# A pre-LayerNorm transformer layer on one NeuronCore: the order of the early steps on four engines, and one added wait on GpSimd

## The chip, the cores and the metric

One NeuronCore of one Trainium2 chip runs the whole kernel. The metric is device microseconds (us) of one execution; the figure given for a kernel is the median of its runs. Engines are named as in the profile: PE is TensorE (PEld its weight loads), DVE is VectorE, ACT is ScalarE, POOL is GpSimd, SP is SyncE, which here only issues DMAs.

## The reference

The input is x of 4 batches, 256 positions and 256 channels, all in float32.

```python
x = x + attention(layernorm(x))
x = x + ffn(layernorm(x))
# attention: q, k, v = h @ Wq.T, h @ Wk.T, h @ Wv.T; rotary q and k; 16 heads of 16
#   mem_out  = linear attention with features elu(.) + 1
#   attn     = softmax(q k^T / 4) v
#   combined = sigmoid(gate) * mem_out + (1 - sigmoid(gate)) * attn;  result combined @ Wo.T
# ffn: hidden = silu(h @ W1.T) * (h @ W3.T)   (1024 wide)
#   hidden = fwht(hidden)   (Walsh-Hadamard transform over the 1024);  result hidden @ W2.T
```

## The kernel before

Five instruction streams are written out by hand, one for each engine, and each engine runs its own in order; semaphores tie them together. There is no scheduler: the order of calls near the end of each engine's function is the order on the chip. The four batches are pipelined by these lists.

To keep float32 accuracy at the speed of the fp32r type, most operands are split in two: ACT rounds a tile to its high part (`_hi`), DVE or POOL subtracts it from the original to get the low part (`_lo`), and PE adds three products (hi·hi, hi·lo, lo·hi).

The Hadamard transform is folded into w2: `hadamard(u, k, low)` (L1320 to L1337) is four matmuls that transform a quarter of w2, the high part or the low one, into a PSUM bank that the exponentials later use as well (`exp_bank` for u = 0 and 1). ACT empties such a bank with `evac_hadamard(u)` (L448) when all parts of u are in.

For attention, q and k of a batch are projected (`project_qk`), rotated on DVE or POOL (`rope_product` L842; sums at L847 on DVE for batch 0, L672 on POOL later; the result is `roped`), split into `part_hi` (ACT, `split_parts`, L357) and `part_lo` (DVE `first_low_part`, L852, for batch 0), and copied by DMA into `q_stack` and `k_stack`, where the parts of a head lie on adjacent rows, so that one matmul adds all the products of a score. The stacks come in two halves of 8 heads (the index c of these functions). The DMAs of the first k half are issued by ACT (`load_first_k`, L471), the rest by SP (`load_stacks`, L296).

`score(n)` (L1189, two matmuls for one head) writes one of two score banks in turn, so `score(n)` waits for `row_maximum(n-2)` on DVE (L831). The maxima go back into q_stack by DMA, `shifted(n)` (L1208) computes the scores again less their maximum, transposed, and `exp_head(n)` on ACT (L405) takes the exponential. `score(0)` waits for six DMAs of the first half.

Beside this, `early_negative_part(0)` (DVE, L856), `exp_elu(0)` (ACT, L371) and `features(0)` (DVE, L863) make the elu features of batch 0, one after the other; on DVE `features(0)` stands ahead of `row_maximum(0)`. `keep_clock(n)` (L1342) is n 128x512 products of zeros that nobody reads, each shown as two matmuls.

On POOL, `w2_raw_low(k)` (L709, four subtractions in all) makes the low parts of w2, and `wide_low` (L702, eight subtractions) those of w1 and w3, which wait for ACT's `split_wide(0)` and `split_wide(1)` (L446). In ACT's list these two stand behind `exp_elu(0)` and `evac_hadamard(0)`. Between the `wide_low` calls POOL makes the rotary sums of batch 1 (L672), for which ACT's `split_parts(1, 0)` waits, which stands ahead of `exp_head(0)`.

Of the kernel before, what the change touches and what calls it, by code (L numbers as in the profile page):

```python
# [88 lines left out]
def build(nc, x, wqT, wkT, wvT, woT, gate, w1T, w3T, w2T, const, out):  # L89
    with ExitStack() as ctx:  # L90
# [110 lines left out]
        def hT_bank(b):  # L201
            return pv_bank if b == 1 else misc_bank[0]
# [30 lines left out]
        def stack_count(b):  # L233
            return 16 * (6 + 7 * b)
# [99 lines left out]
        def _(act):  # L334
# [11 lines left out]
            def evac_hT(b):  # L346
                act.wait_ge(hT_ps, b + 1)
                if b >= 1:
                    act.wait_ge(qk_ps, DC * b)
                    act.wait_ge(v_ps, b)  # L350
                act.activation(hT_hi[:], hT_bank(b)[:], ACT.Copy).then_inc(hT_hi_s, 1)

            def split_parts(b, c):
                act.wait_ge(rope_sum, DC * b + c + 1)
                if b >= 1:
                    act.wait_ge(stack_in[c], stack_count(b - 1))
                act.activation(part_hi[:, c], roped[:, c], ACT.Copy).then_inc(part_hi_s, 1)  # L357

            def evac_v(b):
                act.wait_ge(v_ps, b + 1)  # L360
                if b < 2:
                    act.wait_ge(v_const, 4)
                else:
                    act.wait_ge(pv_group, NG * (b - 1))
                    act.wait_ge(mem_ps, b - 1)
                act.activation(v_strips[b % 2][:, :, :, 0:HD],
                               v_bank[b][:].rearrange("p t (h e) -> p t h e", e=HD), ACT.Copy).then_inc(v_sb, 1)

            def exp_elu(b):
                act.wait_ge(neg_s, b + 1)  # L370
                act.activation(elu, elu, ACT.Exp).then_inc(elu_s, 1)  # L371
# [91 lines left out]
            def split_w2_raw(k):  # L463
                act.wait_ge(w2_in, 16)
                act.activation(w2_hi[:, k:FC:2, :], w2_in_raw[:, k:FC:2, :], ACT.Copy).then_inc(w2r_hi_s, 1)

            def load_first_k():
                act.wait_ge(stack_zero, 2)
                for src, ready, s in ((part_hi, part_hi_s, 0), (part_hi, part_hi_s, 1), (part_lo, part_lo_s, 2)):
                    act.wait_ge(ready, 1)  # L470
                    act.dma_start(k_stack[ROW_AT[s]:P:ROW_STEP, 0:HH, :].bitcast(F32),  # L471
                                  src[:, 0, 1, :].bitcast(F32)).then_inc(stack_in[0], 16)
# [6 lines left out]
            for k in range(0, 2):  # L479
                split_w2_raw(k)  # L480
            split_parts(0, 0)
            load_first_k()
            evac_v(0)
            split_parts(0, 1)
            evac_hT(1)
            exp_elu(0)
            split_wide(0)
            evac_hadamard(0)
# [165 lines left out]
        def _(pool):  # L654
# [3 lines left out]
            def ln_power(n):  # L658

                if n == 0:  # L660
                    pool.wait_ge(mhalf_set, 1)
                pool.wait_ge(ln_ve, n + 1)
                if n >= 1:
                    pool.wait_ge(ln_xn, TT * n)
                pool.tensor_tensor(rstd[:], var_eps[:], mhalf[:], ALU.pow).then_inc(ln_rstd, 1)
# [39 lines left out]
            def w2_raw_low(k):  # L705
                pool.wait_ge(w2r_hi_s, k + 1)
                for a in range(2):
                    chunks = slice(4 * a + k, 4 * a + 4, 2)
                    pool.tensor_tensor(w2_lo[:, chunks, :], w2_in_raw[:, chunks, :], w2_hi[:, chunks, :].bitcast(F32),  # L709
                                       ALU.subtract).then_inc(w2r_lo_s, 1)  # L710
# [7 lines left out]
            pool.memset(k_stack[:].bitcast(F32), 1.0).then_inc(stack_zero, 1)  # L718
            pool.memset(zeros[:], 0.0).then_inc(zeros_set, 1)
            ln_power(1)  # L720
            for k in range(0, 2):
                w2_raw_low(k)
            for k in range(0, 2):
# [53 lines left out]
        def _(dve):  # L777
# [72 lines left out]
            def first_low_part(c):  # L850
                dve.wait_ge(part_hi_s, c + 1)
                dve.tensor_tensor(part_lo[:, c], roped[:, c], part_hi[:, c].bitcast(F32), ALU.subtract).then_inc(part_lo_s, 1)  # L852

            def early_negative_part(b):
                dve.wait_ge(rope_sum, DC * (b + 1))
                dve.tensor_scalar(elu, roped[:], 0.0, None, ALU.min).then_inc(neg_s, 1)  # L856

            def features(b):

                dve.wait_ge(elu_s, b + 1)  # L860
                if b >= 1:
                    dve.wait_ge(lin_ps, 2 * b)
                dve.scalar_tensor_tensor(out=feat[:].rearrange("p c m n -> p (c m n)"),  # L863
                                         in0=roped[:].rearrange("p c m n -> p (c m n)"), scalar=1.0,
                                         in1=elu.rearrange("p c m n -> p (c m n)"),
                                         op0=ALU.add, op1=ALU.max).then_inc(feat_s, 1)
# [106 lines left out]
            rope_product(0, 3)  # L973
            first_low_part(0)
            first_rope_sum(1)
            early_negative_part(0)
            low_hT(1)
            first_low_part(1)
            features(0)
            for k in range(0, 8):  # L980
                row_maximum(k)
# [140 lines left out]
        def _(pe):  # L1122
# [3 lines left out]
            def claim(bank):  # L1126
                if bank.name in free:
                    pe.wait_ge(*free[bank.name])
                return bank
# [38 lines left out]
            def project_v(b, tt):  # L1168
                pe.wait_ge(hT_hi_s, b + 1)
                pe.wait_ge(hT_lo_s, b + 1)  # L1170
                if b == 0:
                    pe.wait_ge(wqkv_hi_s, 3)
                    pe.wait_ge(wqkv_lo_s, 3)
                bank = claim(v_bank[b]) if tt == 0 else v_bank[b]
                rows = slice(tt * P, tt * P + P)
                for k in range(DC):
                    mm = three(bank[:, tt, :], (hT_hi[:, k, rows], hT_lo[:, k, rows]),
                               (wqkv_hi[:, 2, k, :], wqkv_lo[:, 2, k, :]), k == 0, k == DC - 1)
                if tt == TT - 1:
                    mm.then_inc(v_ps, 1)  # L1180
                free[bank.name] = (v_sb, b + 1)

            def score(n):
                b, h = divmod(n, NH)
                if h % HH == 0:
                    pe.wait_ge(stack_in[h // HH], stack_count(b))
                bank = claim(score_bank[n % 2])
                for tt in range(TT):
                    mm = pe.matmul(bank[:, tt, :], q_stack[:, h, tt * P:tt * P + P], k_stack[:, h, :],  # L1189
                                   start=True, stop=True)  # L1190
                mm.then_inc(score_ps, 1)
                free[bank.name] = (rowmax_s, n + 1)
# [127 lines left out]
            def hadamard(u, k, low):  # L1320
                if low:
                    pe.wait_ge(w2r_lo_s, 2 * k + 2)
                else:
                    pe.wait_ge(had_r_s, 1)
                    pe.wait_ge(w2r_hi_s, k + 1)
                first = k == 0 and not low
                bank = claim(had_bank[u]) if first else had_bank[u]
                part = w2_lo if low else w2_hi
                for a in range(2):
                    for b in range(2):  # L1330
                        flip = (a & u // 2) ^ (b & u % 2)
                        mm = pe.matmul(bank[:, k, :], had_r[:, flip, :], part[:, 4 * a + 2 * b + k, :],
                                       start=(first and a == 0 and b == 0), stop=(low and a == 1 and b == 1), skip_group_check=True)
                if k == 1 and low:
                    mm.then_inc(had_ps, 1)
                free[bank.name] = (had_sb, u + 1)


            def keep_clock(count):
                zero = mem[:].rearrange("p c h e -> p (c h e)")  # L1340
                for _ in range(count):
                    pe.matmul(score_bank[0][:], zero[:, 0:P], zero, start=True, stop=True)  # L1342
# [10 lines left out]
                for u in range(2):  # L1353
                    hadamard(u, k, False)
            transpose_rows(1)
            keep_clock(2)
            hadamard(0, 0, True)
            hadamard(1, 0, True)
            hadamard(2, 0, False)
            hadamard(2, 1, False)  # L1360
            project_v(1, 0)
            score(0)
            hadamard(0, 1, True)
            score(1)
            hadamard(1, 1, True)
            score(2)
            project_v(1, 1)
            for k in range(3, 5):
                score(k)
            project_qk(1, 0)  # L1370
            score(5)
            project_qk(1, 1)
            for k in range(6, 8):
                score(k)
            transpose_features(0)
            project_qk(1, 2)
            score(8)
# [306 lines left out]
```

## Time and profile before

| what | us |
|---|---|
| median of three runs | 187.69 |
| the runs | 186.14, 187.69, 187.72 |
| the profiled execution | 187.91 |
| its span, first to last instruction | 186.1 |
| PE busy (95% of the span) | 176.3 |
| DVE busy (81%) | 150.1 |
| ACT busy (52%) | 97.4 |
| POOL busy (47%) | 87.0 |

The profiled execution took 1.8 us outside its span. The durations used below all come from it. Busy shares are means over the whole span; the change touches only the first quarter, which has to be read by itself.

### The profile page before, as it was taken

What the parts mean: (1) busy time and instruction counts of PE and PEld (TensorE: products, weight loads), DVE (VectorE), ACT (ScalarE), POOL (GpSimd) and SP (SyncE); (2) the same over time, 40 slices, a digit from 0 to 9 for tenths busy, and PEclk for the clock granted to TensorE, in tenths of its full rate; (3) what the DMA queues carried; (4) which work ended last, traced back from release to release, by engine and by line L of the source; (5) the groups of instructions that cost most, each with busy time, mean ns of one, the idle gap of its engine ahead of it and who ended that gap; (6) DMA issues with size and microseconds to landing.
All of it is one profiled execution on the core that took longest, in us unless ns stands there. A gap on an engine that the chain in (4) does not pass through costs nothing.

```text
span 186.1 us, 4047 instructions
## 1 busy us (share of the span) xinstructions
PE 176.3 (95%) x1462; PEld 156.9 (84%) x1462; DVE 150.1 (81%) x319; ACT 97.4 (52%) x195; POOL 87.0 (47%) x83
## 2 busy tenths in 40 slices
PE   6995999987999999999999999999999999999993
PEld 3494799965976898799799989979979998999992
DVE  7699789999999999898798889879866389845451
ACT  3541782784386667656275537655443682233260
POOL 8659069991686222951456507142230332413352
PEclk9999699999999999999999999999999999999999
DMA  5997450605105004200600321023000010000001
GB/s 158 323 393 273 117 135 1 173 4 146 32 4 149 27 0 104 79 4 4 170 2 4 100 80 48 12 77 103 0 4 0 4 56 5 0 4 28 30 0 56
DMA packets 12767, 13.53 MB, mean 73 GB/s; under 512 B 1516, under 2 KB 11980, under 8 KB 12748
## 3 DMA queue, kind: packets, MB, share of 16 engines
q1 hardware_dynamic: 11356, 12.10, 21.5%
q10 hardware_dynamic: 1392, 1.19, 2.3%
q8 instruction: 11, 0.18, 0.4%
q14 instruction: 8, 0.07, 0.1%
HBM read 5.71 MB, written 1.05 MB: 36 GB/s over the span
## 4 chain that ended last, share of the span: by engine, by line
PE 77%; SPq 7%; DVE 5%; DMA 5%; issue 3%; ACT 1%; POOL 1%; DVEq 0%; POOLq 0%; ACTq 0%
PE score_bank L1289 10%; PE exp_bank L1208 8%; PE score_bank L1189 8%; PE down_bank L1311 8%; SPq L296 5%; PE pv_bank L1223 5%; PE exp_bank L1289 5%; PE score_bank L1293 5%; DMA k_stack<-part_lo 5%; PE score_bank L1342 4%; PE down_bank L1315 4%; PE pv_bank L1267 3%; PE misc_bank L1255 3%; PE exp_bank L1293 2%; PE misc_bank L1160 2%
## 5 line engine op out<-in xcount | busy, mean ns | idle before, releaser
L690 POOL TENSOR_TENSOR hid_lo<-wide_raw,hid_hi 128x256 fp32r<-128x256 f32 x32 | 23.7, 748 | 59.8 <-ACT hid_hi L435 59.8
L831 DVE TENSOR_REDUCE rowmax_pad<-score_bank 128x2 f32<-128x512 f32 x64 | 42.5, 685 | 7.4 <-PE score_bank L1189 6.7
L405 ACT ACTIVATE prob<-exp_bank 128x512 f32<-128x512 f32 x48 | 27.2, 598 | 9.4 <-PE exp_bank L1208 7.9
L1189 PE MATMUL score_bank<-k_stack,q_stack 128*128 128x256 f32 x128 | 25.5, 293 | 0.6 <-DMA k_stack<-part_lo 0.3
L1208 PE MATMUL exp_bank<-q_stack,k_stack 128*128 128x256 f32 x128 | 25.3, 296 | 0.2 <-ACT prob L405 0.2
L1189 PEld LDWEIGHTS score_bank<-k_stack,q_stack 128*128 128x128 f32 x128 | 19.2, 189 | 2.3 <-DMA k_stack<-part_lo 1.2
L1289 PE MATMUL score_bank<-h2T_hi,w_hi 128*128 128x256 f32 x80 | 21.1, 287 | 0.0
L435 ACT ACTIVATE hid_hi<-wide_raw 128x256 fp32r<-128x256 f32 x32 | 13.0, 414 | 14.4 <-DVE wide_raw L945 7.0
L1289 PE MATMUL score_bank<-h2T_hi,w_lo 128*128 128x256 f32 x80 | 20.5, 279 | 0.0
L1208 PEld LDWEIGHTS exp_bank<-q_stack,k_stack 128*128 128x128 f32 x128 | 19.1, 189 | 1.7 <-issue 0.8
L1311 PE MATMUL down_bank<-w_hi,hid_hi 128*128 128x256 f32 x64 | 17.0, 288 | 0.0
L1311 PE MATMUL down_bank<-w_lo,hid_hi 128*128 128x256 f32 x64 | 16.4, 279 | 0.0
L1293 PE MATMUL score_bank<-h2T_lo,w_hi 128*128 128x256 f32 x80 | 15.8, 279 | 0.0
L1289 PEld LDWEIGHTS score_bank<-h2T_hi,w_hi 128*128 128x128 f32 x80 | 15.1, 189 | 0.5 <-issue 0.4
L1289 PEld LDWEIGHTS score_bank<-h2T_hi,w_lo 128*128 128x128 f32 x80 | 15.1, 189 | 0.1
L702 POOL TENSOR_TENSOR w_lo<-wide_raw,w_hi 128x512 fp32r<-128x512 f32 x8 | 10.1, 1286 | 6.2 <-ACT w_hi L446 6.2
L1315 PE MATMUL down_bank<-w_hi,hid_lo 128*128 128x256 f32 x64 | 12.7, 279 | 0.0
L1289 PE MATMUL exp_bank<-h2T_hi,w_hi 128*128 128x256 f32 x48 | 12.5, 283 | 0.0
L1289 PE MATMUL exp_bank<-h2T_hi,w_lo 128*128 128x256 f32 x48 | 12.2, 279 | 0.0
L1293 PEld LDWEIGHTS score_bank<-h2T_lo,w_hi 128*128 128x128 f32 x80 | 12.2, 188 | 0.0
L1311 PEld LDWEIGHTS down_bank<-w_lo,hid_hi 128*128 128x128 f32 x64 | 12.1, 189 | 0.1
L1311 PEld LDWEIGHTS down_bank<-w_hi,hid_hi 128*128 128x128 f32 x64 | 12.1, 189 | 0.1
(147 smaller groups left out, 451.9 us busy)
## 6 DMA issues: line engine op xcount, KB each, us to landing
q_stack<-part_hi SPq DMA_DIRECT2D x16, 128.0 KB
k_stack<-part_hi SPq DMA_DIRECT2D x14, 128.0 KB
xs<-in_x SPq DMA_DIRECT2D x4, 256.0 KB, 3.1
prob<-in_w2T SPq DMA_DIRECT2D x1, 1024.0 KB, 9.3
wide_raw<-in_w1T SPq DMA_DIRECT2D x1, 1024.0 KB, 11.3
wide_raw<-in_w3T SPq DMA_DIRECT2D x1, 1024.0 KB, 12.6
q_stack<-part_lo SPq DMA_DIRECT2D x8, 128.0 KB
out_y<-xs SPq DMA_DIRECT2D x8, 128.0 KB, 1.8
```

Source lines behind the costliest of these rows:

```text
L296: sp.dma_start((q_stack, k_stack)[m][ROW_AT[s]:P:ROW_STEP, HH * c:HH * c + HH, :].bitcast(F32), src[:, c, m, :].bitcast(F32)).then_inc(sta ...
L405: act.activation(prob_of(n), exp_bank[n % 2][:], ACT.Exp, scale=SCALE).then_inc(prob_s, 1)
L435: act.activation(hid_hi[:, n % 3, :], ffn_work[n % 3], ACT.Copy).then_inc(hid_hi_s, 1)
L690: pool.tensor_tensor(hid_lo[:, n % 3, :], ffn_work[n % 3], hid_hi[:, n % 3, :].bitcast(F32), ALU.subtract).then_inc(hid_lo_s, 1)
L702: pool.tensor_tensor(w13_lo[:, m, k, cols], wide_raw[:, m, k, cols], w13_hi[:, m, k, cols].bitcast(F32), ALU.subtract).then_inc((w1_lo_s, ...
L831: dve.tensor_reduce(rowmax[g % 2][:, h, :], score_bank[n % 2][:], AX.X, ALU.max).then_inc(rowmax_s, 1)
L1189: mm = pe.matmul(bank[:, tt, :], q_stack[:, h, tt * P:tt * P + P], k_stack[:, h, :], start=True, stop=True)
L1208: mm = pe.matmul(bank[:, tt, :], k_stack[:, h, tt * P:tt * P + P], q_stack[:, h, :], start=True, stop=True)
L1289: pe.matmul(bank[:, m, :], w[:, m, k, cols], h2T_hi[:, k, :], start=(k == 0 and w is w13_hi), stop=False)
L1293: mm = pe.matmul(bank[:, m, :], w13_hi[:, m, k, cols], h2T_lo[:, k, :], start=False, stop=(k == DC - 1))
L1311: pe.matmul(bank[:, tt, :], hid_hi[:, n % 3, tt * P:tt * P + P], w[:, c, :], start=(c == 0 and tt == 0 and w is w2_hi), stop=False, skip_g ...
L1315: mm = pe.matmul(bank[:, tt, :], hid_lo[:, n % 3, tt * P:tt * P + P], w2_hi[:, c, :], start=False, stop=(c == FC - 1), skip_group_check=True)
```

## The change

It changes no operation's size. ACT turns `evac_hT(1)` (the high part of the transposed rows of batch 1) out ahead of the k DMAs, and splits the second half of q and k ahead of `evac_v(0)`. POOL waits for the first `part_lo` before its four w2 subtractions. DVE makes the elu's negative part after the second low part and not before. PE does both v projections of batch 1 and the high pieces of Hadamard quarter 2 first, then the first two scores, then the low pieces of quarters 0 and 1 between later scores; `keep_clock` has one more product.

```diff
@@ ScalarE @@
             split_parts(0, 0)
+            evac_hT(1)
             load_first_k()
+            split_parts(0, 1)
             evac_v(0)
-            split_parts(0, 1)
-            evac_hT(1)
             exp_elu(0)
             split_wide(0)
             evac_hadamard(0)
@@ GpSimd @@
             ln_power(1)
+            pool.wait_ge(part_lo_s, 1)
             for k in range(0, 2):
                 w2_raw_low(k)
@@ VectorE @@
             first_rope_sum(1)
-            early_negative_part(0)
             low_hT(1)
             first_low_part(1)
+            early_negative_part(0)
             features(0)
@@ TensorE @@
             transpose_rows(1)
-            keep_clock(2)
+            keep_clock(3)
+            project_v(1, 0)
+            project_v(1, 1)
+            hadamard(2, 0, False)
+            hadamard(2, 1, False)
+            score(0)
+            score(1)
             hadamard(0, 0, True)
             hadamard(1, 0, True)
-            hadamard(2, 0, False)
-            hadamard(2, 1, False)
-            project_v(1, 0)
-            score(0)
+            score(2)
             hadamard(0, 1, True)
-            score(1)
+            score(3)
             hadamard(1, 1, True)
-            score(2)
-            project_v(1, 1)
-            for k in range(3, 5):
-                score(k)
+            score(4)
             project_qk(1, 0)
```

The first place is ACT's stream from the split of w2 to the first split of w1 (`w_hi<-wide_raw`); `hT_hi<-pv_bank` is `evac_hT(1)`, and the second `part_hi<-roped` is `split_parts(0, 1)`.

```order
 L465 ACTIVATE w_hi<-prob 128x4x256 x2
 L357 ACTIVATE part_hi<-roped 128x512
+L351 ACTIVATE hT_hi<-pv_bank 128x512
 L471 DMA k_stack<-part_hi 16x8x256 x2
 L471 DMA k_stack<-part_lo 16x8x256
+L357 ACTIVATE part_hi<-roped 128x512
 L366 ACTIVATE v_strips<-down_bank 128x32x16
-L357 ACTIVATE part_hi<-roped 128x512
-L351 ACTIVATE hT_hi<-pv_bank 128x512
 L371 ACTIVATE prod<-prod 128x1024
 L446 ACTIVATE w_hi<-wide_raw 128x2048
```

The three k DMAs now stand behind the batch 1 rows, and the second split behind these DMAs alone.

The second place is PE's stream from the low Hadamard products of quarters 0 and 1 (`exp_bank<-w_lo,had_r`) to the second score, before:

```order
L1332 MATMUL exp_bank<-w_lo,had_r 128x256 x8
L1332 MATMUL down_bank<-w_hi,had_r 128x256 x8
L1133 MATMUL misc_bank<-wqkv_hi,hT_hi 128x256
L1134 MATMUL misc_bank<-wqkv_lo,hT_hi 128x256
L1135 MATMUL misc_bank<-wqkv_hi,hT_lo 128x256
L1133 MATMUL misc_bank<-wqkv_hi,hT_hi 128x256
L1134 MATMUL misc_bank<-wqkv_lo,hT_hi 128x256
L1135 MATMUL misc_bank<-wqkv_hi,hT_lo 128x256
L1189 MATMUL score_bank<-k_stack,q_stack 128x256 x2
L1332 MATMUL exp_bank<-w_lo,had_r 128x256 x4
L1189 MATMUL score_bank<-k_stack,q_stack 128x256 x2
```

And the same place now, behind the two v projections of batch 1 (its lines are one higher, since one line was added above):

```order
L1333 MATMUL down_bank<-w_hi,had_r 128x256 x8
L1190 MATMUL score_bank<-k_stack,q_stack 128x256 x4
L1333 MATMUL exp_bank<-w_lo,had_r 128x256 x8
L1190 MATMUL score_bank<-k_stack,q_stack 128x256 x2
L1333 MATMUL exp_bank<-w_lo,had_r 128x256 x4
L1190 MATMUL score_bank<-k_stack,q_stack 128x256 x2
```

Scores 0 and 1 moved ahead of the eight low products, and `hadamard(0, 1, True)`, the last part of quarter 0, moved from behind score 0 to behind score 2.

The third place is DVE's stream around the first row maxima, now: `prod<-roped` is `early_negative_part(0)`, which stood directly behind the second `roped<-prod` before.

```order
L853 TENSOR_TENSOR part_lo<-roped,part_hi 128x512
L848 TENSOR_TENSOR roped<-prod 128x512
L821 TENSOR_TENSOR hT_lo<-pv_bank,hT_hi 128x512
L853 TENSOR_TENSOR part_lo<-roped,part_hi 128x512
L857 TENSOR_SCALAR prod<-roped 128x1024
L864 SCALAR_TENSOR_TENSOR feat<-roped,prod 128x1024
L832 TENSOR_REDUCE rowmax_pad<-score_bank 128x2 x8
```

The negative part moved behind the second low part; `features` and the row maxima follow it as before.

## Rows read from the trace of the kernel before

**Rows 1.** Busy time by stretch: the engines' columns, then granted clock, DMA share, GB/s.

```profile
15.40:18.80 3.40, 1.17 (x6) 0.88 (x7) 3.40 (x4) 0.28 (x1) 3.30 (x3) 1.00 0.71 214
18.90:22.20 3.30, 3.30 (x10) 2.08 (x9) 2.28 (x5) 2.27 (x4) 0.00 (x0) 0.50 0.34 91
22.30:48.00 25.70, 23.88 (x202) 21.43 (x202) 24.39 (x42) 16.20 (x26) 17.36 (x14) 1.00 0.35 96
48.00:186.00 138.00, 134.01 (x1182) 123.22 (x1181) 107.72 (x244) 72.10 (x156) 55.23 (x55) 1.00 0.14 39
```

**Rows 2.** Timeline of DVE: start us, us taken, instruction, idle time before.

```profile
6.01 0.74 DVE L815 TENSOR_SCALAR xn<-xs,mv,rstd 128x256 f32<-128x256 f32 x2 [0.88 <-POOL rstd L665]
...
13.22 1.80 DVE L847 TENSOR_TENSOR roped<-prod 128x512 f32<-128x512 f32 x1
14.94 2.63 DVE L815 TENSOR_SCALAR xn<-xs,mv,rstd 128x256 f32<-128x256 f32 x2
...
18.10 1.15 DVE L852 TENSOR_TENSOR part_lo<-roped,part_hi 128x512 fp32r<-128x512 f32 x1
19.17 0.68 DVE L847 TENSOR_TENSOR roped<-prod 128x512 f32<-128x512 f32 x1
19.89 0.69 DVE L856 TENSOR_SCALAR prod<-roped 128x1024 f32<-128x1024 f32 x1
...
22.77 1.22 DVE L863 SCALAR_TENSOR_TENSOR feat<-roped,prod 128x1024 f32<-128x1024 f32 x1
24.50 2.10 DVE L831 TENSOR_REDUCE rowmax_pad<-score_bank 128x2 f32<-128x512 f32 x3 [0.51 <-PE score_bank L1189]
```

**Rows 3.** Timeline of POOL.

```profile
13.18 5.53 POOL L709 TENSOR_TENSOR w_lo<-prob,w_hi 128x512 fp32r<-128x512 f32 x4 [1.23 <-ACT w_hi L465]
...
27.45 5.02 POOL L702 TENSOR_TENSOR w_lo<-wide_raw,w_hi 128x512 fp32r<-128x512 f32 x4 [0.55 <-ACT w_hi L446]
32.60 1.29 POOL L672 TENSOR_TENSOR roped<-prod 128x512 f32<-128x512 f32 x1
```

**Rows 4.** Timeline of ACT; ACTq rows are its DMA issues.

```profile
15.05 0.63 ACT L357 ACTIVATE part_hi<-roped 128x512 fp32r<-128x512 f32 x1 [1.00 <-DVE roped L847]
15.77 1.28 ACTq L471 DMA_DIRECT2D k_stack<-part_hi  x2
19.28 0.54 ACTq L471 DMA_DIRECT2D k_stack<-part_lo  x1
...
21.42 1.06 ACT L371 ACTIVATE prod<-prod 128x1024 f32<-128x1024 f32 x1
22.37 1.91 ACT L446 ACTIVATE w_hi<-wide_raw 128x2048 fp32r<-128x2048 f32 x1
24.97 0.60 ACT L453 ACTIVATE att<-exp_bank 128x512 f32<-128x512 f32 x1 [0.69 <-PE exp_bank L1332]
25.46 1.91 ACT L446 ACTIVATE w_hi<-wide_raw 128x2048 fp32r<-128x2048 f32 x1
...
34.69 2.51 ACT L405 ACTIVATE prob<-exp_bank 128x512 f32<-128x512 f32 x4
...
39.36 0.60 ACT L385 ACTIVATE wide_raw<-misc_bank 128x512 f32<-128x512 f32 x1 [0.70 <-PE misc_bank L1255]
```

**Rows 5.** Timeline of PE.

```profile
7.35 1.02 PE L1342 MATMUL score_bank<-mem 128*128 128x512 f32 x2
...
17.63 0.66 PE L1146 MATMUL pv_bank<-cst,xn 128*128 128x128 f32 x4 [2.26 <-DVE xn L815]
...
22.41 1.11 PE L1332 MATMUL down_bank<-w_hi,had_r 128*128 128x256 f32 x8
...
24.30 0.63 PE L1332 MATMUL exp_bank<-w_lo,had_r 128*128 128x256 f32 x4
```

**Rows 6.** The chain of work that ended last, in order of time, ahead of batch 1's scores.

```profile
39.88 0.81 SPq L288
...
43.95 3.75 DMA k_stack<-part_lo
```

More of the change, by code:

```diff
@@ L1372, in _ @@
             project_qk(1, 1)
-            for k in range(6, 8):
-                score(k)
+            score(6)
+            score(7)
             transpose_features(0)
```

## Prediction

> **What bounds the kernel now.** I read the busy time by stretch first [rows 1]. From 48 us to the end PE is busy 134.0 of 138.0 us: it is the bound there, the change touches nothing in it, and what is early or late at 48 us stays so to the end. The time that could be had lies ahead. From 15.4 to 18.8 PE is busy 1.17 of 3.40 us, and from 18.9 to 22.2 it is busy all the time at a granted clock of 0.50, 1.2 GHz in place of 2.4: it had just waited 2.26 us [rows 5], and for 3.3 us it does half the work, so about 1.7 us more are lost. The reader is to see the same moment on DVE: the timeline of DVE [rows 2] holds a rope sum of 1.80 us that takes 0.68 at 19.17, a pair of xn that takes 2.63 after 0.74 at 6.01, and a part_lo of 1.15. In just these the four w2 passes of POOL run, 13.18 to 18.71 [rows 3]. PE waited for that xn. Then the timeline of ACT [rows 4]: what stands behind what there decides my forecast. Last, in the chain of waits [rows 6], a DMA queue starts batch 1's second life at 39.88, when the eighth shifted score is through, and its last DMA takes until 47.70.
>
> **The wait on POOL: the first parts come early.** Without w2 passes beside them, DVE's three steps lose 1.12 (1.80 to 0.68), 1.89 (2.63 to 0.74) and 0.47 (1.15 to 0.68) us, 3.5 in all [rows 2]. Worked forward from 13.22: sum done at 13.9, xn at 14.6, the last rope product (0.55 from xn's end, 17.57, to part_lo's start, 18.10) at 15.2, first part_lo at 15.8 where it was 19.25. The rows of batch 1 are turned when PE has done its Hadamard pieces, at 15.37 (17.63 less 2.26), in 0.66: 16.0 and not 18.3 [rows 5]. So the 2.26 us go, and with them I take the half clock from 18.9.
>
> **What is queued behind that wait.** POOL's four passes now start at about 15.9 and last 5.5 us [rows 3], to 21.4; as the second rope sum (15.7 to 16.4) is already on, perhaps to 21.9. POOL itself is late for nothing: its next work waits for ACT. Hadamard's low pieces need the passes, and they too come later now. But DVE now meets those passes in the second half: the second part_lo and the negative part, which ran alone at 19.89 in 0.69 [rows 2].
>
> The four w2 passes took 5.53 us beside DVE's blocked work, four of the same size at 27.45 only 5.02 [rows 3]: POOL loses too, some 0.5 us. The Trainium skill's page "SBUF — State Buffer", section "SBUF: two separate sides", says that VectorE and GpSimd take a shared pair of ports for a whole instruction, and that the one that comes second waits in full. By that rule the passes end at 21.9; were only DVE held up, at 21.4. The two ends below differ by this.
>
> **ACT's order.** Turning the rows out takes ACT from 16.0 to 16.6. Only then come the three DMA issues for k, 1.28 + 0.54 [rows 4], with the gaps to 18.5, and behind them the second split, 0.63, to 19.2. The second part_lo therefore comes to DVE in the middle of POOL's third pass, which ends at 19.7 to 20.1, and is done at 20.25 to 20.7. Next is POOL's fourth pass, to 21.5 to 21.9, and only behind it the negative part, done at 22.05 to 22.5; before it was done at 20.58. exp_elu (1.06) follows to 23.15 to 23.6, where it ended at 22.48 [rows 4]; features (1.22) to 24.35 to 24.8, where they ended at 23.99 [rows 2]. The first row maximum stands behind features on DVE. It started at 24.50. So it starts between 0.15 us sooner and 0.3 later: none of the 3.4 us of lead reaches it.
>
> **PE.** Turned rows to 16.0; keep_clock(3) is six matmuls of some 0.43 to 0.51 [rows 5], to 18.6 to 19.1; twelve v products at 0.12 (the pitch within a full-clock group: 1.11 for eight with the tail) 1.4; eight Hadamard pieces about 1.0: score 0 at 21.0 to 21.5; before, the first row maximum was still waiting for it up to 24.50 [rows 2], so it comes some 3 us sooner. Its last DMA is issued at 18.5; even by the longest landing shown, 3.75 from the start of an issue [rows 6], it is there at 21.7. Scores 0 and 1 and the eight low pieces take 1.5: PE is through at 22.5 to 23.2. Score 2 (two matmuls, 0.24 at the same pitch) waits for the first maximum, 0.69, to 25.1 to 25.5: PE stands for 2 to 3 us. At 17.63 a wait of 2.26 was followed by the half clock [rows 1, 5]; I take it that it is here too.
>
> **What the late maximum holds up.** The last piece of quarter 0 now stands behind score 2: 0.24 + 0.63 [rows 5], to 25.95 to 26.4 at full clock. evac_hadamard(0) was at 24.97 to 25.57; it ends at 26.55 to 27.0, and split_wide(1) right behind it [rows 4], so both are 1.0 to 1.45 late. POOL's third wide pass was already waiting for that split, 0.55 us [rows 3], then has no gap up to the rope sum at 32.60, whose result ACT splits ahead of exp_head(0), 34.69. All of these are 1.0 to 1.45 late. At half clock the piece is later by another 0.3 to 0.7, and PE, which is due for all the work up to the row-maximum transposition, by up to 1.7, with the exponentials 1.75 late. ACT then has 0.70 us in hand: at 39.36 it was waiting for PE [rows 4]. So the eighth shifted score, and the stack load behind it, are late by 0.3 to 0.75 at full clock, and by up to 1.05 at half clock on PE's way (1.75 less 0.70) and 1.45 on POOL's (1.45 + 0.7 less 0.70). I take 1.1, near the middle of the half-clock values (0.6 to 1.45), above it a little since PE and POOL are late together.
>
> The other edits: the extra keep_clock product (0.9 us) and the earlier v products lie in time in which PE would stand anyway; without that cover the product costs its 0.9. evac_v(0) moves behind two other steps but ends at 19.7, ahead of the Hadamard piece that claims its bank at about 20.5.
>
> The sum is made on the profiled execution: 187.91 (186.1 of span and 1.8 around it) plus 1.1 is 189.0. That run lies 0.22 over the median of those shown, so for a median I predict 187.69 + 1.1 = 188.8.
>
> **The rivals.**
> - The clock holds at 2.4 GHz through the new wait. For it: the wait may be as short as 1.9 us and PE runs dense before it. Against: 2.26 us did it once. Then +0.3 to +0.75: 188.2.
> - The slack of 0.70 isn't there. The lateness of POOL's rope sum reaches memory and lin as well, since PE runs through one list, and ACT finds lin no sooner. Then the whole 1.75 to 2.15 stays: 189.7. It decides once PE's own work reaches read_memory late; against it, PE's pieces ahead of that are then long done.
> - DVE gets between the passes: the second split comes at 18.8 and not 19.2, part_lo slips in ahead of the third pass and the negative part ahead of the fourth. This is one pass, 1.2 us, less: first maximum at 23.6, 0.9 sooner than before. The late Hadamard piece holds POOL to its old times, so between -0.9 and 0: 187.2. It needs ACT's three issues to take 0.4 us less than in rows 4.
> - The lead is carried: features are not late, as neither pass blocks them, and PE's scores, some 3 us early, pull the rest along: 187.7 - 2.9 = 184.8, faster. For it: PE is the bound of what follows [rows 1]. Against it: features stand first on DVE, and they end the chain just worked out; only a cheap negative part and a first maximum below 22.5 would do it.
>
> **How the numbers follow.** Forecast 0.38, clock holds 0.27, slack gone 0.15, DVE between the passes 0.12, lead carried 0.08. A measurement of this kernel can tell about 1% from no change, 1.88 us: under 185.8 is faster, over 189.6 slower. Faster: the carried lead 0.08 and 0.03 of the case between the passes, 0.11. Slower: most of the case without slack, 0.13, and 0.08 from the upper side of the forecast, 0.21. The rest, 0.68, is within 1%. The range reaches down to 186.8, into the case between the passes, and up to 190.0, over the case without slack; it leaves out the carried lead and a little on each side. The runs before alone spread from 186.1 to 187.7, which the range takes in on the low side only in part.
>
> **What would show it.** Right: part_lo near 15.8 and the turned rows near 16.0; the second part_lo and the negative part longer than 1 us, with w2 passes beside them; exp_elu ending past 22.5; the first row maximum at 24.3 to 24.8 behind features; PE waiting about 2 to 3 us ahead of the third score, and a granted clock of 0.50 soon after; split_wide(1) and the rope sum on POOL a microsecond or more later than 25.46 and 32.60. Wrong: a first maximum below 23.5, no wait on PE there, or exp_head(0) at 34.7 or sooner.

## The result: no slower, a little faster at best

| kernel | median, us (runs) | ratio to the kernel before, 95% interval |
|---|---|---|
| before, beside the changed kernel | 187.41 (20) | |
| changed | 186.31 (20) | 0.9946 [0.9924, 0.9968] |
| before, beside two later measurements | 187.17 and 187.20 (23 each) | |
| changed, two later measurements | 187.28 and 186.62 (12 each) | 1.0000 [0.9969, 1.0032], 0.9974 [0.9945, 1.0003] |

The medians are over all runs, the ratios over those within 1.5% of the fastest of their kernel. 188.8 was forecast, slower by 1.1. The first measurement has the change about 1 us faster, the later two 0 and 0.5 us. The profiled execution took 185.04 us with a span of 183.2. One profile against one is coarse here: the start of the program alone, up to the first rope sum on DVE, ends between 13.0 and 14.5 us in the profiles below, as the first loads land. So I compare places by their distance from that first rope sum (13.13 in the changed kernel, 13.22 in the one before).

The timeline of DVE in the changed kernel, beside [rows 2]:

```profile
13.13 0.68 DVE L848 TENSOR_TENSOR roped<-prod 128x512 f32<-128x512 f32 x1
13.73 0.73 DVE L816 TENSOR_SCALAR xn<-xs,mv,rstd 128x256 f32<-128x256 f32 x2
...
14.97 0.68 DVE L853 TENSOR_TENSOR part_lo<-roped,part_hi 128x512 fp32r<-128x512 f32 x1
...
18.18 1.01 DVE L853 TENSOR_TENSOR part_lo<-roped,part_hi 128x512 fp32r<-128x512 f32 x1 [1.32 <-ACT part_hi L357]
19.11 1.79 DVE L857 TENSOR_SCALAR prod<-roped 128x1024 f32<-128x1024 f32 x1
22.03 1.23 DVE L864 SCALAR_TENSOR_TENSOR feat<-roped,prod 128x1024 f32<-128x1024 f32 x1 [1.13 <-ACT prod L371]
23.17 3.38 DVE L832 TENSOR_REDUCE rowmax_pad<-score_bank 128x2 f32<-128x512 f32 x5
```

The stalls of the first half are gone, and the first part_lo is written at 15.65, 3.6 us sooner. In the second half part_lo and the negative part are longer, as forecast, but part_lo comes at 18.18 and not at 19.2, and the first row maximum stands at 10.04 us behind the rope sum where it was 11.28.

The timeline of POOL, beside [rows 3]; the four passes take 6.31 us, three of them some 1.7 and one 1.29, so each of DVE's blocked steps costs a pass some 0.4:

```profile
15.74 6.31 POOL L709 TENSOR_TENSOR w_lo<-prob,w_hi 128x512 fp32r<-128x512 f32 x4 [3.90 <-DVE part_lo L853]
...
27.40 5.02 POOL L702 TENSOR_TENSOR w_lo<-wide_raw,w_hi 128x512 fp32r<-128x512 f32 x4 [0.99 <-ACT w_hi L446]
32.38 1.27 POOL L672 TENSOR_TENSOR roped<-prod 128x512 f32<-128x512 f32 x1
```

The timeline of ACT, beside [rows 4]:

```profile
15.47 0.60 ACT L351 ACTIVATE hT_hi<-pv_bank 128x512 fp32r<-128x512 f32 x1 [0.99 <-PE pv_bank L1147]
15.53 1.29 ACTq L471 DMA_DIRECT2D k_stack<-part_hi  x2
16.86 0.61 ACTq L471 DMA_DIRECT2D k_stack<-part_lo  x1
17.52 0.63 ACT L357 ACTIVATE part_hi<-roped 128x512 fp32r<-128x512 f32 x1 [1.45 <-issue]
...
20.93 1.06 ACT L371 ACTIVATE prod<-prod 128x1024 f32<-128x1024 f32 x1 [2.30 <-DVE prod L857]
...
25.41 1.90 ACT L446 ACTIVATE w_hi<-wide_raw 128x2048 fp32r<-128x2048 f32 x1
```

This is the row to look at: the first DMA issue begins at 15.53, while the turned rows (15.47 to 16.07) are still being written. The issue stands behind that instruction in the program, but waits only for its own semaphores.

Busy time by stretch, beside [rows 1]: PE is busy throughout from 15.4 to 21.9, then waits 2.0 us for the first row maximum, and the granted clock holds at 1.00 in all of it.

```profile
15.40:18.80 3.40, 3.40 (x16) 1.97 (x15) 2.08 (x4) 1.71 (x3) 3.06 (x3) 1.00 0.91 257
18.90:21.90 3.00, 3.00 (x25) 2.72 (x23) 2.00 (x2) 0.97 (x1) 3.00 (x2) 1.00 0.58 145
21.90:23.90 2.00, 0.01 (x1) 0.00 (x0) 1.87 (x3) 1.89 (x2) 0.19 (x2) 1.00 0.66 181
24.00:48.00 24.00, 22.61 (x191) 20.33 (x192) 22.20 (x43) 14.17 (x25) 18.55 (x16) 1.00 0.24 70
```

The timeline of PE: the third score with its wait, the turned rows of batch 2, and batch 1's first score.

```profile
23.91 0.51 PE L1190 MATMUL score_bank<-k_stack,q_stack 128*128 128x256 f32 x2 [2.00 <-DVE rowmax_pad L832]
...
41.11 0.66 PE L1147 MATMUL misc_bank<-cst,xn 128*128 128x128 f32 x4 [0.94 <-DVE xn L816]
...
45.96 0.74 PE L1190 MATMUL score_bank<-k_stack,q_stack 128*128 128x256 f32 x4
```

The lead of 1.24 us at the first row maximum is 1.65 us at the turned rows of batch 2 (27.98 us behind the rope sum; before 29.63). In this profile it arrives in full at batch 1's first score, 32.83 us behind the rope sum where the kernel before has 47.75 less 13.22, 34.53: 1.70 us. But that score needs the stack DMAs, and they start only 0.9 us sooner (25.77 for 26.66). In the changed kernel's two later profiles (experiments 10 and 14) PE waits for them; in the third:

```profile
47.03 0.74 PE L1190 MATMUL score_bank<-k_stack,q_stack 128*128 128x256 f32 x4 [0.72 <-DMA k_stack<-part_lo]
```

That is 33.44 us behind its rope sum (13.59): 1.1 us of the lead are left. Over the whole span PE waits under 0.2, 1.2 and 1.3 us for stack DMAs in the three profiles, whose executions took 185.04, 187.86 and 187.27.

One thing about the kernel before has to be known to read all this: its profile shows the rarer case. For its runs beside the experiments, and for all runs of the other kernels, the mean granted clock of the execution is known. It is 0.988 to 0.991 in each of the five profiled executions with a stretch at half clock between 18 and 30 us, the kernel before among them (0.991), and 0.997 to 1.000 in the twelve without one. By this mark the clock fell in 21 of 98 executions of the kernel before, and these are 0.8 us longer (medians 187.82 and 186.99). In the changed kernel it fell in 9 of 44, 1.9 us longer (188.24 and 186.36). So the half clock of [rows 1] is not in the median of the kernel before, and its going can be only a small part of any gain there.

### The profile page after: what moved, and what is told of

It reads as the page before. It is cut to its first block, busy times and chain, and to the rows that moved or that the text cites. A ratio compares the mean times of both kernels' runs of the same rounds, so it can differ in the third digit from the quotient of the medians.

```text
span 183.2 us, 4052 instructions
## 1 busy us (share of the span) xinstructions
PE 174.6 (95%) x1464; PEld 156.1 (85%) x1464; DVE 146.3 (80%) x319; ACT 97.3 (53%) x195; POOL 87.5 (48%) x83
## 4 chain that ended last, share of the span: by engine, by line
PE 79%; POOL 5%; ACT 3%; DVE 3%; issue 3%; SPq 2%; DMA 1%; ACTq 1%; DVEq 0%; POOLq 0%
PE score_bank L1290 10%; PE exp_bank L1209 8%; PE down_bank L1312 8%; PE pv_bank L1224 7%; PE score_bank L1190 7%; PE exp_bank L1290 6%; PE score_bank L1294 5%; PE pv_bank L1268 4%; PE down_bank L1316 4%; POOL w_lo L702 4%; PE misc_bank L1256 3%; PE exp_bank L1294 3%; PE score_bank L1343 3%; PE misc_bank L1161 2%; SPq L296 2%
## 5 line engine op out<-in xcount | busy, mean ns | idle before, releaser
L690 POOL TENSOR_TENSOR hid_lo<-wide_raw,hid_hi 128x256 fp32r<-128x256 f32 x32 | 23.6, 745 | 59.2 <-ACT hid_hi L435 59.2
L1190 PEld LDWEIGHTS score_bank<-k_stack,q_stack 128*128 128x128 f32 x128 | 19.2, 189 | 3.2 <-DVE rowmax_pad L832 2.2
L1294 PE MATMUL score_bank<-h2T_lo,w_hi 128*128 128x256 f32 x80 | 15.8, 279 | 0.0
L1224 PE MATMUL pv_bank<-prob,v_strips 128*32 128x256 f32 x192 | 12.0, 382 | 0.0
```

The source lines that it names most:

```text
L690: pool.tensor_tensor(hid_lo[:, n % 3, :], ffn_work[n % 3], hid_hi[:, n % 3, :].bitcast(F32), ALU.subtract).then_inc(hid_lo_s, 1)
L1224: mm = pe.matmul(bank[STRIP * j:STRIP * j + STRIP, g % 2, :], v_strips[b % 2][:, tt, h, :], prob_of(NH * b + h)[:, tt, :], start=(tt == 0) ...
L1294: mm = pe.matmul(bank[:, m, :], w13_hi[:, m, k, cols], h2T_lo[:, k, :], start=False, stop=(k == DC - 1))
```

## The experiments

Unless another base is named, each edit is made to the changed kernel. Two theories stood against each other at first: A, what counts is when ACT's second split ends, as that sets where DVE's second part_lo and negative part fall between POOL's passes; B, what counts is the half clock that went. What is said below of the clock of executions without a profile goes by the mean granted clock, as above.

**1. The k DMAs held until the turned rows are written**, which is what the prediction had taken for granted.

```diff
             evac_hT(1)
+            act.wait_ge(hT_hi_s, 2)
             load_first_k()
```

> The changed kernel, with one wait more: ACT issues the three k DMAs only when the turned rows of batch 1 are written, as the prediction had taken for granted. Theory A (the second split on ACT, and with it the place of DVE's second part_lo and negative part between POOL's passes, decides): the DMA issues run from 16.1 to 18.0, the second split ends at 18.7, part_lo falls behind POOL's third pass, the negative part behind the fourth, the first row maximum starts at 24.4 to 24.8 and not at 23.2; about 1 us slower than the changed kernel, 187.3, ratio to the kernel before 0.998 to 1.003. Rival theory B (the gain is the half clock that is gone, whatever comes early): no difference from the changed kernel, ratio 0.994, as long as the granted clock stays at 1.00.

Measured: 189.28, 1.0109 [1.0061, 1.0157], slower, and more so than expected. Its timeline of ACT, then of DVE (first rope sum 14.00):

```profile
16.34 0.60 ACT L351 ACTIVATE hT_hi<-pv_bank 128x512 fp32r<-128x512 f32 x1 [0.99 <-PE pv_bank L1148]
16.96 1.34 ACTq L471 DMA_DIRECT2D k_stack<-part_hi  x2
18.34 0.62 ACTq L471 DMA_DIRECT2D k_stack<-part_lo  x1
19.01 0.63 ACT L357 ACTIVATE part_hi<-roped 128x512 fp32r<-128x512 f32 x1 [2.07 <-issue]
```

```profile
19.67 1.62 DVE L854 TENSOR_TENSOR part_lo<-roped,part_hi 128x512 fp32r<-128x512 f32 x1 [1.95 <-ACT part_hi L357]
21.22 1.78 DVE L858 TENSOR_SCALAR prod<-roped 128x1024 f32<-128x1024 f32 x1
24.13 1.23 DVE L865 SCALAR_TENSOR_TENSOR feat<-roped,prod 128x1024 f32<-128x1024 f32 x1 [1.12 <-ACT prod L371]
25.27 1.28 DVE L833 TENSOR_REDUCE rowmax_pad<-score_bank 128x2 f32<-128x512 f32 x2
```

The second part_lo now waits out most of a pass (1.62 for 1.01), and the first maximum is 11.27 us behind the rope sum; the prediction had 11.1 to 11.6. One wait of 0.6 us on ACT turns the change from no loss into a loss. The clock fell too, in five of the six executions, so A and B were not yet apart.

**2. ACT's old order.**

```diff
             split_parts(0, 0)
-            evac_hT(1)
             load_first_k()
-            split_parts(0, 1)
             evac_v(0)
+            split_parts(0, 1)
+            evac_hT(1)
```

> The changed kernel with ACT's old order: k DMAs first, then evac_v(0), the second split, and the rows of batch 1 last. Theory A: the rows come at 18.1, hT_lo on DVE ahead of the second part_lo at 18.8, so part_lo again meets POOL's third pass and the negative part its fourth; first row maximum at 24.2 to 24.8, 187.2, ratio 0.997 to 1.002. Theory B: PE's v products start 1 to 1.3 us later but ahead of its wait, no half clock, ratio 0.994 to 0.996.

Measured: 189.42, 1.0115 [1.0072, 1.0158]. The rows come at 18.23, hT_lo pushes part_lo behind the third pass (19.46, 1.54 us), the first maximum is at 11.25, and the clock falls, after a wait on PE of 2.05 us. It fell in all six executions. Both theories had it too fast, by 1 to 2%: neither expected a half clock here.

**3. Without POOL's wait**, and **4. the kernel before with POOL's wait alone.**

```diff
             ln_power(1)
-            pool.wait_ge(part_lo_s, 1)
             for k in range(0, 2):
                 w2_raw_low(k)
```

> The changed kernel without POOL's wait for the first part_lo; the orders of ACT, DVE and PE stay. Both theories: the w2 passes are back at 13 us, the rope sum, xn and part_lo take 1.8, 2.6 and 1.15 us again, PE waits 2 us and the clock falls to 0.50. Theory A: the second part_lo and the negative part then meet no pass, first row maximum at 24.0 to 24.5, time near the kernel before, ratio 0.997 to 1.003. Theory B: all of the gain is gone and more, since the v products and the first scores run at half clock: ratio 1.000 to 1.008.

> The kernel before with POOL's wait alone; all other orders as before. Theory A: the negative part meets the first pass and is done near 18.0, exp_elu at 19.2, features at 21.6, the first score near 21.2 to 21.7, so the first row maximum is at 21.7 to 22.5, earlier than in the changed kernel (23.2); the last low piece of quarter 0 waits for POOL's fourth pass, to 22.6, and the second w1/w3 split starts near 23.1 in place of 25.4. About 2 us faster than the kernel before, ratio 0.987 to 0.991. Theory B: no PE wait at 15.4 and no half clock, the same gain as the changed kernel, ratio 0.994.

Measured: 187.46, 1.0008 [0.9974, 1.0041] without the wait, and 187.46, 1.0018 [0.9984, 1.0051] with the wait alone. Neither end of the change shows a gain by itself. In the profile of experiment 3 the first rope sum happened to start (13.40) just ahead of POOL's first pass (13.41) and took 0.68; the clock stayed, against both theories, as it did in 9 of the 12 executions. The ratio lies in both theories' ranges. Experiment 4 is a plain miss of theory A: PE's old order puts the low Hadamard pieces ahead of the first score, and they must now wait for POOL's passes. Its timeline of PE, and its busy time by stretch:

```profile
20.39 1.38 PE L1333 MATMUL exp_bank<-w_lo,had_r 128*128 128x256 f32 x8 [1.85 <-POOL w_lo L709]
21.57 1.91 PE L1333 MATMUL down_bank<-w_hi,had_r 128*128 128x256 f32 x8
...
24.56 0.46 PE L1190 MATMUL score_bank<-k_stack,q_stack 128*128 128x256 f32 x2
```

```profile
18.60:20.30 1.70, 0.00 (x0) 0.00 (x0) 1.38 (x3) 1.70 (x3) 1.70 (x2) 1.00 1.14 210
21.30:24.60 3.30, 3.30 (x18) 3.30 (x17) 1.82 (x1) 0.94 (x1) 3.30 (x3) 0.50 0.67 161
```

PE waits 1.85 us and the clock falls to 0.50, as it did in 8 of the 12 executions. The first score comes 10.16 us behind the rope sum (14.40), only 0.7 sooner than before (10.85). With PE's old order the wait on POOL gained nothing.

**5 to 7. Taking away PE's new wait.** In 5 the first two row maxima stand ahead of features, in 6 the last piece of quarter 0 ahead of score 2, in 7 both.

```diff
+            row_maximum(0)
+            row_maximum(1)
             features(0)
-            for k in range(0, 8):
+            for k in range(2, 8):
                 row_maximum(k)
```

```diff
+            hadamard(0, 1, True)
             score(2)
-            hadamard(0, 1, True)
             score(3)
```

> The changed kernel with row maxima 0 and 1 ahead of features on DVE. Theory A (features, behind exp_elu, hold back the first row maximum and through score 2 PE and the last low piece of quarter 0): first maximum near 21.0 to 21.7, the wait of 2.0 us on PE ahead of score 2 gone, the third maximum at 23.4 to 23.8 in place of 24.45, the second split of w1/w3 at 24.3 in place of 25.4; about 1 us faster than the changed kernel, ratio to the kernel before 0.986 to 0.991. Rival theory B (what the change gave was the half clock alone, which is gone already): no further gain, 0.993 to 0.996.

> The changed kernel with the last low piece of quarter 0 ahead of score 2. Theory A: the piece runs when POOL's fourth pass is done, near 22.1, ScalarE's second split of w1/w3 moves from 25.4 to 24.3 and POOL's third wide pass from 27.4 to 26.4; the first row maximum stays at 23.2, and DVE's rope products, which the rope sum on POOL needs too, stay: 0 to 0.4 us faster than the changed kernel, ratio 0.992 to 0.995. Theory B: the same as the changed kernel, 0.994.

> The changed kernel with both: row maxima 0 and 1 ahead of features, and the last low piece of quarter 0 ahead of score 2. Theory A: like the maxima alone, since score 2 no longer waits there: ratio 0.986 to 0.991. Theory B: 0.993 to 0.996.

Measured: 185.46, 0.9922 [0.9886, 0.9958]; 186.75, 0.9978 [0.9943, 1.0013]; 185.29, 0.9915 [0.9883, 0.9947]. With the maxima ahead of features, the first one is 7.7 us behind the rope sum in experiment 7, not 10.0. The gain is 0.8% on the kernel before. The medians lie between theory A's range (0.986 to 0.991) and theory B's (0.993 to 0.996), and the intervals reach into both. The clock tells more: it fell in none of the 24 executions of 5 and 7, but those executions of 6 in which it held, too, have a median of 186.61, 1.2 to 1.3 us longer. So there was something left to have behind features. The Hadamard piece by itself shows no gain clear of the noise.

**8 and 12. The negative part in its old place**, the one edit of DVE undone, measured twice.

```diff
             first_rope_sum(1)
+            early_negative_part(0)
             low_hT(1)
             first_low_part(1)
-            early_negative_part(0)
             features(0)
```

> The changed kernel with the old place of the negative part, right behind the second rope sum. Theory A: it meets POOL's first pass and is done near 18.0; exp_elu follows evac_v at 18.6 to 19.7, features end at 21.0 to 22.2 in place of 23.25, but hT_lo comes 1.2 us later and PE's v products with it, first score 21.4 in place of 20.25, first maximum near 22.2 in place of 23.2; 0.5 to 1 us faster than the changed kernel, ratio 0.988 to 0.992. Theory B: hT_lo and with it PE are later, so no gain or a loss: 0.994 to 1.000.

> The kernel with the negative part back in its old place once more, against the changed kernel of the same call. Theory A: 0.5 to 1.5 us faster than the changed kernel, ratio 0.985 to 0.992, first row maximum 8.5 to 9.0 us after the first rope sum. Theory B: the first result was luck, ratio 0.994 as the changed kernel.

Measured: 184.59, 0.9883 [0.9831, 0.9936], and 185.56, 0.9907 [0.9871, 0.9943], against 187.28 of the changed kernel measured beside the second. The clock fell in none of these 12 executions; those of the changed kernel in which it held have a median of 186.86 there, so 1.3 us of the gain are not the clock's. These are the lowest ratios here, though the intervals of 5 and 7 overlap them. Timeline of DVE in experiment 8 (first rope sum 13.09):

```profile
16.25 1.64 DVE L857 TENSOR_SCALAR prod<-roped 128x1024 f32<-128x1024 f32 x1
17.82 0.68 DVE L821 TENSOR_TENSOR hT_lo<-pv_bank,hT_hi 128x512 fp32r<-128x512 f32 x1
18.41 1.16 DVE L853 TENSOR_TENSOR part_lo<-roped,part_hi 128x512 fp32r<-128x512 f32 x1
19.71 2.11 DVE L864 SCALAR_TENSOR_TENSOR feat<-roped,prod 128x1024 f32<-128x1024 f32 x1
21.75 1.96 DVE L832 TENSOR_REDUCE rowmax_pad<-score_bank 128x2 f32<-128x512 f32 x3
```

The negative part meets the first pass, but DVE would have waited for ACT's split then anyway; exp_elu, which ends at 19.68, holds features up by only 0.1 us, and the first maximum is 8.66 us behind the rope sum. Features now run beside a pass and take 2.11 us for 1.23. The Trainium skill, "SBUF — State Buffer", section "SBUF: two separate sides", counts a VectorE operation with two inputs in SBUF among those that a GpSimd operation reading SBUF shuts out; this row agrees, since features read two SBUF tiles.

**9, 13 and 15. The clock and the order, apart.** 13 and 15 are the first experiment's kernel, 15 as it was, 13 with three products of zeros in PE's wait, and 9 with six.

```diff
             hadamard(1, 0, True)
+            keep_clock(3, pv_bank)
             score(2)
```

> The first experiment's kernel (k DMAs only after the turned rows) with six products of zeros more on PE in the wait ahead of score 2, into a bank that is free there, so that the clock has no idle time to fall on. Theory A (order; the half clock adds to it): first row maximum where the first experiment had it, 11.3 us after the first rope sum, but no 0.50; PE's 1.7 us at half clock come back, so 1.0 to 1.8 us faster than the first experiment, ratio to the kernel before 1.001 to 1.006. Theory B (the clock alone makes the difference): all of the loss against the changed kernel goes, ratio 0.994 to 0.997. Theory C (the clock adds nothing): ratio 1.009 to 1.012.

> The first experiment's kernel with three products of zeros, six matmuls of 0.43 us, 2.6 us in all, in PE's wait of 3.1 us ahead of score 2, so that they end before it does. Theory A (the order costs some, the half clock the rest): first row maximum 11.2 to 11.3 us after the first rope sum, score 2 not later than in the first experiment, clock 1.00 throughout, ratio to the kernel before 1.002 to 1.007. Theory B (all of the loss is the clock): as the changed kernel, 0.994 to 1.000. Theory C (the clock costs nothing here): as the first experiment, 1.009 to 1.012.

> The first experiment's kernel once more, beside the warm one and the changed kernel. Theory A and C: 1.008 to 1.013, with a granted clock of 0.50 for 3.4 us behind the wait ahead of score 2; if the clock does not fall in its profile, theory A has it near the warm kernel.

Experiment 9 was sized wrongly: six products are twelve matmuls, 5.31 us, and put score 2 off by some 1.5 us. It measured 188.90, 1.0078 [1.0048, 1.0108]. Experiment 13 measured 187.40, 1.0018 [0.9991, 1.0045], and 15, beside it, 189.43, 1.0131 [1.0097, 1.0165]. In 13 and 15 the first maximum is in the same place, 11.26 and 11.25 behind the rope sum. So of the 2.8 us between 15 and the changed kernel beside it (experiment 14, 186.62), 2.0 go with the idle time on PE and 0.8 with the order. Busy time by stretch around the end of PE's wait, in experiment 1, then in 15, then in 13:

```profile
23.00:25.80 2.80, 0.00 (x0) 0.00 (x0) 1.68 (x3) 2.76 (x2) 0.00 (x0) 1.00 0.52 141
26.00:29.20 3.20, 3.19 (x15) 3.19 (x16) 1.94 (x3) 1.50 (x2) 2.49 (x2) 0.50 0.00 0
```

```profile
23.30:26.20 2.90, 0.00 (x0) 0.00 (x0) 1.78 (x3) 2.86 (x2) 0.00 (x0) 1.00 0.53 141
26.40:29.60 3.20, 3.20 (x27) 3.19 (x28) 2.84 (x5) 2.29 (x2) 2.40 (x2) 1.00 0.00 0
```

```profile
23.40:26.30 2.90, 2.53 (x6) 0.76 (x4) 1.78 (x4) 2.85 (x2) 0.00 (x0) 1.00 0.50 140
26.50:29.70 3.20, 3.20 (x27) 3.19 (x28) 2.85 (x5) 2.27 (x2) 2.42 (x2) 1.00 0.00 0
```

1 and 15 are the same program at the same point of its work: 15 matmuls in 3.2 us in the one, 27 in the other. The turned rows of batch 2 come 31.39 us behind the rope sum in 1, 29.21 in 15 (and in 13), 2.2 us for one fall of the clock. The profiled execution of 15 is the one of its six in which the clock held; in the other five the mean granted clock was 0.989 to 0.991, and in all twelve of 13 it was 0.999 or 1.000. One thing stays open: the two executions of this program in which the clock held took 188.25 and 188.76, some 1 us more than 13's median, so the 2.0 us may not all be the clock's. In one of these and in 13 the places compared agree up to the turned rows of batch 2.

**10 and 14. The changed kernel again.**

> The changed kernel once more, beside the others of this call. All theories: ratio 0.992 to 0.997; by theory A PE waits some 2 us ahead of score 2, and the first row maximum starts about 10.0 us after the first rope sum.

> The changed kernel beside the others of this call, since its two measurements so far, 0.9946 and 1.0000, leave its gain open. If the gain of the trace, 1.1 us or more at batch 1's first score, reaches the end: 0.992 to 0.997. If later waits for the stacks' DMAs give it back: 0.998 to 1.002.

The ratios are in the first table. Their first maxima are 10.02 and 10.01 us behind the rope sum, the turned rows of batch 2 27.97 and 27.96, and PE's wait is 2.0 us with the clock held in both: the early part repeats to 0.03 us. 10 misses its expectation, 0.992 to 0.997, with 1.0000; the two expectations of 14 are not decided by 0.9974. The clock fell in 4 and 3 of the 12 executions.

**11. PE's old order** with everything else changed: `keep_clock(2)`, low pieces, high pieces of quarter 2, one v product, then the scores as before.

> The changed kernel with PE's old order (keep_clock(2), the low Hadamard pieces ahead of the first scores); POOL's wait and the orders of ACT and DVE stay new. Theory A: the low pieces wait on PE for POOL's second pass, near 18.7, so PE stands 1.5 us there; first score near 21.3 to 21.8, still ahead of features, so the first row maximum stays within 0.5 us of the changed kernel's, and unless the clock falls the ratio is 0.993 to 0.998. Rival theory B: the wait for the passes brings the half clock back, as in the kernel with POOL's wait alone, ratio 0.998 to 1.004.

Measured: 187.16, 0.9997 [0.9964, 1.0030], in theory B's range (0.998 to 1.004), but the profile is confounded. PE had waited 0.53 us for w2's high part in this execution, ACT turned out the rows 3.19 us behind the rope sum where the changed kernel has 2.34 to 2.46, part_lo fell behind the third pass (18.92, 1.48 us), and the clock fell after a wait of 2.06 us ahead of score 2, not behind POOL's passes as B had it. It fell in 3 of the 12 executions. The profile suggests how near the changed kernel is to the other case: some 0.7 to 0.85 us of lateness at the turned rows would put it there.

## Why the prediction was wrong

- **The lead of the first half** was right: first part_lo at 15.65 (forecast 15.8), turned rows at 15.44 (16.0), half clock behind 18.9 gone, all of it shown by the rows. But that half clock was counted as time to be had, and most executions of the kernel before do not have it.
- **What is queued behind POOL's wait** was right in kind: part_lo and the negative part took 1.01 and 1.79 us beside the passes.
- **The step that failed is ACT's order**: "Only then come the three DMA issues for k". They began 0.06 us after the start of turning out the rows (15.47), not at its end (16.07), and in all 1.07 us sooner than the sum had them: 0.54 by this overlap, the rest because ACT could begin on the rows 0.53 sooner (forecast 16.0). The Trainium skill, "Perfetto Trace Analysis", section "DVE / Act Engine Instruction (TENSOR_ADD, Activation, etc)", has the sequencer free for the next instruction once it has pushed one into the wait queue; the row at 15.53 agrees. I had read the ACTq rows of [rows 4] as if the engine itself did them. With the second split at 17.52 DVE's part_lo gets in ahead of POOL's third pass, which is the rival "DVE gets between the passes" (first maximum forecast at 23.6 for it, measured 23.17). The rival got there by another way: it asked for issues that take 0.4 us less, and they took 1.29 and 0.61, no less than in [rows 4]. That this step decides, experiment 1 shows: there the rows are as early (2.34 us behind the rope sum in both), and the one wait that makes the sentence true brings the late first maximum, the longer wait on PE and the loss.
- **The clock after PE's new wait**: the wait was there, 2.0 us, in the forecast's 2 to 3, and the clock held in all three profiles of the changed kernel, and by the mean clock in 35 of its 44 executions. This was the rival "the clock holds"; the forecast had the fall from a single execution of the kernel before.
- **Two sizes were off in the other direction.** In the kernel with the DMAs held back the loss was 2.0 to 2.5 us by the two ratios where 1.1 stood for it: with PE's idle time filled 2.0 of it go (experiments 13 and 15), and I had put some 0.6 on the half clock (1.1 less the middle of 0.3 to 0.75). The order alone cost 0.3 us against the kernel before (1.0018, with 1 inside its interval), as the rival with a holding clock had it, 0.3 to 0.75.
- **The rest**: the exponentials and the stack load were not late but a little early. ACT had its second w1/w3 split at 25.41, where it was before (25.46), the first exponential came at 34.22 (34.69 before), and DVE's earlier maxima brought memory and xn forward. That the three measurements of the changed kernel range from 0.9946 to 1.0000, with an early part that repeats, is settled only in part: the clock fell in 2 of 20, 4 of 12 and 3 of 12 executions, but the others still have medians of 186.26, 186.86 and 186.36. The profiles differ in when the first loads land and in the waits for the stack DMAs (0.72 us at 47.03).

## What to carry to other kernels

Where two engines shut each other out for whole instructions, a fraction of a microsecond decides which pass a step falls behind, so work out the arrival of the late operand from what its issuing engine really waits for, and bring DMA issues into that sum as sequencer time: here they began beside the running instruction ahead of them (0.06 us after its start), while the instruction behind them waited for the last issue (17.47, then 17.52). When a wait is moved, look at what the waiter's work will then lie beside: here it met the next steps of the same chain, and undoing one line of the change (the negative part) was worth 0.6 to 0.9% more. Align two profiles at the first event that the change can reach before comparing times. And a profile is one execution: before a stretch at half clock goes into a sum, see in how many of the other executions the mean granted clock is as low.

## What the runs showed of the hardware

- The length of PE's wait does not tell whether the clock falls. It fell after 1.85 us (experiment 4), 2.05 (2), 2.06 (11), 2.26 (before) and 3.14 (1), and held through 2.00 (changed and 14), 2.01 (10) and 3.06 (15); 1 and 15 are one program.
- A w2 pass on POOL takes 1.25 to 1.3 us alone, 1.65 to 1.75 with a DVE step of 0.7 us ahead of it, and 2.27 with features beside it (experiment 8): POOL pays for DVE's steps as DVE does for POOL's.
